# The right tap of a depthwise convolution goes from VectorE to GpSimd, and three steps behind it stand later

### What does this kernel compute?

```python
h = bit_linear(x, w1)                      # 256 -> 1024, x quantized per token, weights to -1, 0, 1
y = depthwise_conv1d(h, conv_w, conv_b)    # along the tokens, three taps, zeros outside
z = gelu(y)                                # as y * (1 + tanh(...)) in some form
out = bit_linear(z, w2)                    # 1024 -> 256, z quantized per token
```

### What does the change do?

GpSimd's list gets `right_tap`, after `gather_results` and ahead of the first `spread_query`; VectorE loses it. On VectorE `add_right` moves from in front of `x_scale` to behind `add_projected`, and `gate_hidden` from there to behind `shift_scores(s - 2, 3)`. On ScalarE `tanh` moves behind `exp_scores(s - 2, 2)` and `move_q`. `scale_hidden` gets a wait so that it doesn't overwrite `hs` before GpSimd has read it.

```diff
@@ GpSimd
+            def right_tap(p):
+
+                for g, bank in enumerate(HIDDEN_BANKS):
+                    pool.wait_ge(BK[bank], read_after(order, bank, f"hidden{g}", p))
+                wait(pool, F["conv_added"], 2 * p)
+                pool.tensor_tensor(taps[1][:, :, :, 0:T - 1], hs[:, :, :, 1:T],
+                                   conv[:, :, 2:3].unsqueeze(3).broadcast_to([128, HFC, 2, T - 1]),
+                                   ALU.mult).then_inc(F["right_made"], 1)
+
             def body1(s):
                 if live(s, 0, PAIRS):
                     gather_results(s)
+                if live(s, 5, PAIRS):
+                    right_tap(s - 5)
                 if live(s, 1, PAIRS):
                     spread_query(s - 1, 0)
...
-            steps(pool, PAIRS, 3, body1)
+            steps(pool, PAIRS, 5, body1)
@@ ScalarE
-                if live(s, 5, PAIRS):
-                    tanh(s - 5)
                 if live(s, 2, PAIRS):
                     exp_scores(s - 2, 2)
                 if live(s, 1, PAIRS):
                     move_q(S, BK, s - 1, 1)
+                if live(s, 5, PAIRS):
+                    tanh(s - 5)
@@ VectorE, scale_hidden
                 wait(dve, F["conv_mid"], HFC * (p - 1) + j1)
+                wait(dve, F["right_made"], p)
@@ VectorE, body1
                 if live(s, 5, PAIRS):
                     left_tap(s - 5)
-                    right_tap(s - 5)
...
                 if live(s, 4, PAIRS):
                     x_unscale(s - 4)
-                if live(s, 5, PAIRS):
-                    add_right(s - 5)
                 if live(s, 4, PAIRS):
                     x_scale(s - 4)
                     x_diagonal(s - 4)
...
                 if live(s, 3, PAIRS):
                     add_projected(s - 3)
                 if live(s, 5, PAIRS):
+                    add_right(s - 5)
+                if live(s, 3, PAIRS):
+                    stats2(s - 3)
+                if live(s, 2, PAIRS):
+                    shift_scores(s - 2, 3)
+                if live(s, 5, PAIRS):
                     gate_hidden(s - 5)
-                if live(s, 3, PAIRS):
-                    stats2(s - 3)
-                if live(s, 2, PAIRS):
-                    shift_scores(s - 2, 3)
+                if live(s, 2, PAIRS):
                     row_sums(s - 2, 0)
```

More of the change, by code:

```diff
@@ L1225, in left_tap @@
                 dve.tensor_tensor(taps[0][:, :, :, 1:T], hs[:, :, :, 0:T - 1], tap_weight(0), ALU.mult).then_inc(F["left_made"], 1)
[L1227 to L1231, removed]
             def add_left(p):
@@ L1437, in body1 @@
                 if live(s, 5, PAIRS):
-                    gate_hidden(s - 5)
+                    add_right(s - 5)
                 if live(s, 3, PAIRS):
@@ L1442, in body1 @@
                     shift_scores(s - 2, 3)
+                if live(s, 5, PAIRS):
+                    gate_hidden(s - 5)
+                if live(s, 2, PAIRS):
                     row_sums(s - 2, 0)
```

### What does the profiler show before the change?

The page is one execution under the profiler, slowest core; times in us unless marked ns, Lnnn a source line. Parts: engine busy times, 40 slices in busy tenths (PEclk is TensorE's granted clock), DMA queues, the critical chain, the costliest instruction groups (busy, mean ns, idle before and its releaser), DMA issues.

```text
span 832.0 us, 20790 instructions
## 1 busy us (share of the span) xinstructions
PE 761.6 (92%) x7213; PEld 700.7 (84%) x7213; DVE 595.5 (72%) x1446; ACT 458.2 (55%) x1047; POOL 384.7 (46%) x521
## 2 busy tenths in 40 slices
PE   4999999999999957999998998999999999999675
PEld 3999999999999946899997988888888888888574
DVE  1467777777778742344322468999999999999894
ACT  1455555555555440222213567788888888877452
POOL 1434545455555532222216577666666666643000
PEclk8999999999999968899998999999999999999579
DMA  5325322000000302677710000000000000000000
GB/s 177 99 66 208 61 62 26 13 8 9 9 16 9 98 15 71 195 223 205 219 46 13 13 9 8 16 15 15 14 16 14 15 14 16 15 9 8 10 13 14
DMA packets 27440, 43.27 MB, mean 52 GB/s; under 512 B 10549, under 2 KB 21722, under 8 KB 26826
## 3 DMA queue, kind: packets, MB, share of 16 engines
q1 hardware_dynamic: 17930, 33.03, 14.0%
q0 software_dynamic: 5808, 5.63, 3.1%
q10 hardware_dynamic: 3600, 3.28, 1.1%
HBM read 34.04 MB, written 7.88 MB: 50 GB/s over the span
## 4 chain that ended last, share of the span: by engine, by line
PE 55%; DVE 26%; issue 12%; DMA 4%; POOL 1%; ACT 1%; SPq 1%; DVEq 0%; ACTq 0%; POOLq 0%
PE bank_h L1553 5%; PE bank_d L1553 5%; PE bank_f L1529 4%; PE bank_e L1529 4%; PE bank_b L1516 4%; PE bank_e L1710 3%; PE bank_g L1538 3%; PE bank_c L1564 3%; PE bank_c L1722 3%; PE bank_f L1710 3%; PE bank_d L1722 3%; PE bank_c L1505 2%; PE bank_a L1505 2%; DVE diff L947 2%; DVE w L1262 2%
## 5 line engine op out<-in xcount | busy, mean ns | idle before, releaser
L497 POOL TENSOR_TENSOR qbd<-qt,consts_f 128x560 f32<-128x560 f32 x128 | 164.1, 1287 | 170.3 <-PE bank_e L1529 90.2
L644 ACT ACTIVATE prob<-diff 112x345 f32<-112x345 f32 x128 | 62.4, 488 | 34.6 <-DVE diff L947 34.5
L1553 PE MATMUL bank_h<-values,pt 69*69 69x68 f32 x1024 | 76.7, 230 | 2.0 <-ACT pt L661 1.7
L1553 PEld LDWEIGHTS bank_h<-values,pt 69*69 69x69 f32 x1024 | 72.1, 146 | 3.2 <-ACT pt L650 2.7
L1529 PEld LDWEIGHTS bank_e<-kt,qbd 128*112 128x112 f32 x640 | 72.2, 180 | 1.2
L1553 PEld LDWEIGHTS bank_d<-values,pt 69*69 69x69 f32 x1024 | 70.5, 143 | 2.2
L1529 PEld LDWEIGHTS bank_f<-kt,qbd 128*112 128x112 f32 x640 | 72.2, 180 | 0.0
L1529 PE MATMUL bank_e<-kt,qbd 128*112 128x69 f32 x640 | 71.9, 260 | 0.0
L1529 PE MATMUL bank_f<-kt,qbd 128*112 128x69 f32 x640 | 71.9, 260 | 0.0
L1553 PE MATMUL bank_d<-values,pt 69*69 69x68 f32 x1024 | 71.8, 226 | 0.0
L650 ACT ACTIVATE pt<-bank_g 69x336 f32<-69x336 f32 x128 | 57.4, 448 | 21.3 <-PE bank_g L1538 18.8
(11 more groups left out here) (205 smaller groups left out, 1901.6 us busy)
## 6 DMA issues: line engine op xcount, KB each, us to landing
w<-in_w SPq DMA_DIRECT2D x25, 512.0 KB, 3.9
w<-in_w SPq DMA_DIRECT2D x1, 4096.0 KB, 14.1
patches<-in_patches SPq DMA_DIRECT2D x16, 222.0 KB, 2.6
expert_results<-prob ACTq DMA_DIRECT2D x25, 128.0 KB
expert_rows<-x SPq DMA_DIRECT2D x16, 138.0 KB
out<-h SPq DMA_DIRECT2D x16, 138.0 KB
f_raw<-in_f SPq DMA_DIRECT2D x2, 1024.0 KB, 7.9
wqkv<-in_wqkv SPq DMA_DIRECT2D x2, 768.0 KB
```

The source lines that it names most:

```text
L497: pool.tensor_tensor(qbd[u % 2][:], q.broadcast_to([128, NG, HPB, QG]), head_mask.unsqueeze(1).unsqueeze(3).broadcast_to([128, NG, HPB, QG ...
L644: act.activation(prob[u % 2][:], diff[u % 2][:], ACT.Exp, scale=DH ** -0.5).then_inc(S["prob_made"], 1)
L1553: ins = mm(heads_out[b][:, hd * (DH + 1):(hd + 1 + AHEAD) * (DH + 1)], pt[u % 2][:, i, :, :].rearrange("k g q -> k (g q)")[:, 0:T], values ...
```

### How long did it take before?

| what | value |
|---|---|
| median of three executions | 833.74 us |
| the profiled execution, its span in the trace | 833.78 us, 832.0 us |
| one full step of the second layer, from one `hidden_max` of VectorE to the next (642.74 to 663.81 us) | 21.07 us |
| an outer tap, or its addition, on VectorE (128x1088) | 1.28 to 1.29 us |
| the tangent on ScalarE (128x1104) | 1.13 us |
| GpSimd's wait for `qt` before its first `qbd` of a step, in the step shown | 4.48 us |
| VectorE, GpSimd busy in 771 to 792 us, with granted TensorE clock 0.58 | 17.54, 1.19 us |
| the right tap of the step after 768 us, a piece of the chain that ended last | 774.90 us, 1.28 us |

### What was expected?

A loop over TensorE and VectorE was to set the full step; 833.7 + 6.6 for twelve longer steps - 3.6 for the last three gave about 836.7. Predicted: 836.5 us, between 824 and 843.

### Did it help?

The edit cost 6.2% of the run time.

The changed kernel took 886.14 us (median of four executions, 883.50 to 888.83) against 833.55 us before: a ratio of 1.0622, 95% interval 1.0591 to 1.0653. The profiled execution took 883.50 us, with a span of 881.7 us. The forecast was 836.5 us and the range ended at 843.

A forecast was written before the change was run, and what follows sets the result against it.

The forecast's parts named there:

- The tap on GpSimd: GpSimd's right tap: estimated 2.9 us for 1088 elements, ending near 659.0 just when the right addition wants it; may add 0.1.
- The 1.2 us freed on VectorE become a wait: VectorE in each full step: the 1.2 us freed turn into a wait for TensorE's scores for the second maximum.
- A loop over both engines: Projection, its addition, VectorE's work to the heads, TensorE again: 1.45 us put in against 1.0 makes steps some 0.45 longer.
- The slack of 1.0 us: Between projection, its addition and the heads in a full step before the change: about 1.0 us to spare.
- 3.6 us back in the last steps: Last three steps, TensorE not full: the tap lies on the chain, and 1.2 us each come back, 3.6 us.

### Why was the prediction wrong?

The prediction said 836.5 us and at most 843; the kernel took 886.14, 52.6 us more than before. The main cause is a collision that the prediction didn't price. GpSimd reaches the right tap just as VectorE has begun the left addition, which reads two tensors from SBUF; the addition then took 3.57 us in place of 1.28 in nine of the ten full steps between the pipeline's filling and draining, and 3.35 in the other, while the tap ran at its full 2.03 us. With the tap put ahead of GpSimd's gather, clear of the left addition, and nothing else altered, the kernel took 837.35 us in place of 886.14: 48.8 of the 52.6 us hung on where GpSimd's tap falls. The later places of the right addition, the tangent and the gate double the price of the collision: with the tap left in it and these three put back, the kernel took 860.47 us in one execution, 26.7 more than before. With GpSimd filling the same tile with zeros at the same place and for as long, reading nothing (the right tap's share is then missing from the output), the left addition took 1.28 us. The Trainium skill's page "SBUF — State Buffer", section "Who interferes with whom", says that a VectorE instruction with two SBUF inputs contends with a GpSimd instruction that reads SBUF and not with one that only writes it, and it calls the ports that the two share an exclusive lock. These traces agree: 3.57 us beside the tap, 1.28 beside the fill, and 1.29 for the scaling of the gate, whose second operand lies in PSUM, beside the tap.

Point by point:

- **The tap on GpSimd: a term mis-sized and set on the wrong engine.** This is the step that failed. The prediction took 2.9 us for the tap from GpSimd's mean of 1.5 us for 560 elements in the kernel before, let the tap end just as the right addition wants it, and allowed 0.1 us a step for a wait there; what the tap would do to VectorE's other instructions stood at nothing. That mean held time in which GpSimd had been held: a query spread of 560 elements took 1.14 us undisturbed and 1.86 us beside VectorE's gate, so the trace before already showed the two engines getting in each other's way. The tap took 2.03 us, and the one that waited was VectorE, on the path: 2.3 us a step at the left addition and 0.9 us where x is scaled (1.48 us in place of 0.60, beside GpSimd's query spread).
- **The 1.2 us freed on VectorE become a wait: held, further than forecast.** With the tap on GpSimd, clear of the left addition, and every other instruction in its old place, the step took 21.08 us, as before, and the kernel 832.2 against 833.8 us, no measurable difference. VectorE was busy 20.03 us of that step and waited 0.48 and 0.47 us for TensorE's products.
- **A loop over both engines (TensorE's projection, its addition, the right addition, the tangent, the gate, the heads, TensorE again) that the later places lengthen by 0.45 us: held in size.** With tap and left addition apart, a full step with the later places took 21.5 us, 0.4 more than the 21.08 with the old places; the ten full steps (the prediction counted twelve) make 3.9 us of the 5.15 between the two kernels. The slack of 1.0 us that the prediction saw in that loop was no room for a shorter step: VectorE's own run from the second row maximum to the release of a bank, with TensorE's answer, already took the 21.08 us. For this reason the step with the tap moved clear and the old places, expected at 20.1 to 20.5 us, stayed at 21.08.
- **3.6 us back in the last steps: mis-sized.** The prediction had 1.2 us come back in each of the last three steps, where TensorE isn't full. From the thirteenth maximum of the gate onwards, where these begin, the kernel before took 63.4 us to its end, the changed kernel 62.2, and the one with the tap moved clear 62.1: about 1.2 us in all. There the left tap and GpSimd's tap meet: GpSimd's takes 3.05 to 3.10 us, and in the last two the left addition behind waits for it, 1.81 and 1.90 us in place of 1.26 and 1.28.
- **What was not thought of: TensorE's clock.** The granted clock, 1.00 in the kernel before from 540 us up to its last steps, was 0.81 to 0.87 in six of the ten steps. Five of these took 26.9 to 27.1 us, their neighbours at 1.00 took 24.4: about 2.5 us each, 12.8 us in all. In every one of the ten TensorE waited 1.7 to 1.8 us for the projection's addition. Five of them ended with a second wait of 2.0 us, for the heads, and behind each of these came a step at 0.81 to 0.87; the other five ended with a wait of 0.6 to 0.7 us, and behind each came a step at 1.00.

The span of the changed kernel is 47.4 us longer than that of the kernel with the tap moved clear, and the ten full steps make up most of it. Against the 21.5 us of a step there, four steps are longer by 2.9 us, five by 5.4 us, and the first by 3.1 us (26.3 against 23.2): 41.8 us. Another 5.5 us arose ahead of them, 3.7 of it in one scaling of x that took 4.31 us beside a gather, the tap and a query spread.

It stays open which of the two engines gets through when they meet. VectorE's left addition started 0.38 us ahead of the tap by the records and waited; its left tap, 0.06 us ahead, went through and GpSimd waited. The later places alone, with the tap left on VectorE, weren't tried.

### What carries over to other kernels?

When an elementwise instruction goes from VectorE to GpSimd, look in the timeline at what VectorE runs at that moment: beside an instruction with two tensors from SBUF, both on float32 here, one engine stood still for about the length of the other's instruction, and it may be the one on the path. A mean over groups hides this: look at the single instructions, where 1.14 and 1.86 us for the same work told of it before the change. Place the moved work beside VectorE instructions that read PSUM; here that was worth 48.8 us and needed no other edit. And before moving anything off a fully busy engine, follow its list from one wait to the next: work ahead of a wait that is only just met buys nothing.

### What did the runs show of the hardware that wasn't expected?

- Writing is enough to hold some VectorE instructions: beside a GpSimd fill, the two `tensor_scalar` instructions that scale x took 1.43 to 1.44 us in place of 0.60 in nine of ten steps, and in the tenth a `tensor_scalar` of two elements a partition took 1.05 us in place of 0.22, while an addition of two SBUF tensors beside the fill ahead of it took its usual 1.28 us.
- A VectorE delay of about 3 us in a step cost up to 5.4 us, where TensorE's waits behind it were followed by a step at a granted clock of 0.81 to 0.87; eight products for the values then took up to 3.20 us in place of 1.92.
- Recorded starts don't show which engine gets through: the left addition waited though its record began 0.38 us ahead of the tap's.
